# An attention and gated FFN block on eight cores: Wq loaded ahead of x5, Q tiles earlier, SP's first loads held back, the last output block in two halves

## The chip, the cores and the metric

The kernel runs on the 8 cores of one Trainium2 chip, each core on its own 1024 rows of the sequence. The metric is the device time of the slowest core in microseconds, as the median over runs. TensorE is called PE, VectorE DVE, ScalarE ACT, GpSimd POOL and SyncE SP.

## The reference

For x of 8192 rows by 2048 features, with 16 heads of 128:

```python
xn = layernorm(x)                                  # no scale or bias, eps 1e-5
q, k, v = xn @ Wq.T, xn @ Wk.T, xn @ Wv.T          # split into 16 heads
s = 30 * tanh((q @ k.T) / sqrt(128) / 30)
s = where(j <= i and i - j < 1024, s, -max)        # causal, window of 1024
attn = softmax(s) @ v @ Wo.T
g = silu(xn @ (sign(W) * mean(abs(W), axis=1)).T + bias)
out = x + attn * g
```

## The kernel before

**Tiling.** A core loads a slab of 2048 rows of x: its own 1024 rows and the 1024 before them, as 16 blocks x0 to x15 of 128 rows (1 MB each in float32). x0 to x7 are its own rows, since `x_row` starts at row 1024. The work on heads runs in 8 groups of two heads (g = 0 to 7). Each group has 20 projection tiles of 128x512 outputs: 8 of K, 8 of V, 4 of Q. While group g is projected, PE also does the scores and values of group g-1 (`attention`). Then come 32 tiles of the FFN and 32 tiles of the output projection (n = 0 to 31, block `ob` of 512 columns by row block `tc`), each with its elementwise work on DVE and a store.

**The head.** In group 0 everything still waits for x. DVE takes the statistics of a block (lines 552 to 560), POOL computes the inverse deviation (`pow`, L248) and writes the normalised block in bf16 in two halves (`xn_tm`, L254), PE transposes it (`x_transpose`, L345, 16 matmuls against the identity) and ACT copies the transposed block from PSUM to `xn_fm` (`x_evict`, L491). `xn_tm` has 4 buffers and `xbuf` 6.

**The order of PE in the head** is written out by hand. Two transposed blocks come first; then tile T is followed by the transposes of block T+3, T0 by those of x2 and x3 (`follow0`). `block0` says what a tile is: T0 and T1 are V of own rows 0 to 511 (they need x0 to x3), T2 and T3 K of the same rows, T4 and T5 V of own rows 512 to 1023 (T5 needs x7), T6 and T7 K of those, T8 to T11 the four Q tiles, T12 to T19 the V and K tiles of the 1024 rows before. PE works in the order of the program, so it waits for a block's transposes also where the next tile doesn't read that block. The idle matmuls of L328 ahead of everything keep PE busy until x0 comes.

**The queues.** x and all weights are loaded from POOL (L235, L230), the weights with a cast from float32 to bf16, so a weight tile of 1 MB in the chip's memory is read as 2 MB. The order of issue at the start is x0, x1, Wv, x2, x3, Wk, x4, x5; then a further block of x behind each normalised one, and Wq behind the second. `xn_done` counts two for each normalised block. SP issues at its start a 256 KB load of the bias (L171) and a 512 KB load of FFN weights for their row means (`nat_load(0)`, L180); `nat_load(1)` waits for `abs_row`, which DVE sends in group 1. ACT loads the identity. At the end SP stores each output tile (L221) when DVE has written it.

**The end.** For each output tile DVE multiplies PSUM with the gate into `om` (L673), adds x into `out_st` (L678), and SP stores 256 KB. PSUM has two banks for these tiles, used in turn.

The lines on which the order hangs:

```python
    def follow0(T):
        if T == 0:
            return (2, 3)
        return (T + 3,) if T <= 12 else ()
...
            if t == 1:
                load(w_q(0), wq[0])
```

Of the kernel before, what the change touches and what calls it, by code (L numbers as in the profile page):

```python
# [25 lines left out]
NXR = 8  # L26
NY = 10
# [11 lines left out]
def build_nc():  # L39
# [98 lines left out]
    def w_q(g):  # L138
        return 3 * g + 2
# [4 lines left out]
    def w_o(ob, half):  # L144
        return 32 + 2 * ob + half
# [10 lines left out]
    def w_half(n):  # L156
        return wring[:, n % NW].rearrange("p (a b) -> p a b", b=512)
# [10 lines left out]
        return (t * 128 + 1024) % SLAB  # L168

    def prog_sync(e):  # L170
        e.dma_start(out=bias0[:], in_=biasb[:, 0:512]).then_inc(R["bias_ld"][0], 16)  # L171
        def alpha_load(ob):
            row = means[32 * ob:32 * ob + 32].rearrange("p b -> (p b)")
            e.dma_start(out=alpha[ob][:], in_=row.partition_broadcast(128)).then_inc(R["alpha_ld"][ob], 16)

        def nat_load(k):

            if k >= 1:
                e.wait_ge(S["abs_row"], k)
            e.dma_start(out=nat[:], in_=wfr.rearrange("(p b) d -> b p d", b=16)[  # L180
                k // 2, :, (k % 2) * 1024:(k % 2) * 1024 + 1024]).then_inc(R["nat_ld"][0], 16)

        for U in range(32):
            if U < 28:

                k = 5 * (U // 4) + (0 if U % 4 == 0 else U % 4 + 1)
                if k < 32:
                    nat_load(k)
                if U % 4 == 0 and k + 1 < 32:
                    nat_load(k + 1)  # L190
            e.wait_ge(S["norm_done"], U + 1)
# [12 lines left out]
            if U == 27:

                for ob in range(1, 4):
                    alpha_load(ob)
                for ob in range(1, 4):
                    e.dma_start(out=bias_sb[:, ob - 1], in_=biasb[:, ob * 512:ob * 512 + 512]).then_inc(
                        R["bias_ld"][ob], 16)  # L210
        def xr_load(n):
            ob, tc = n // 8, n % 8
            e.dma_start(out=xr[:, n % NXR], in_=xs[1024 + tc * 128:1024 + tc * 128 + 128,
                                                   ob * 512:ob * 512 + 512]).then_inc(R["xr_ld"][n % NXR], 16)

        for n in range(NXR):
            xr_load(n)
        for n in range(32):
            ob, tc = n // 8, n % 8
            e.wait_ge(S["out_done"], n + 1)  # L220
            e.dma_start(out=y[tc * 128:tc * 128 + 128, ob * 512:ob * 512 + 512],  # L221
                        in_=out_st[n % NY][:]).then_inc(R["y_st"][n % NY], 16)
            if n + NXR < 32:
                xr_load(n + NXR)
        for i in range(NY):
            e.wait_ge(R["y_st"][i], 16 * ((32 - i + NY - 1) // NY))

    def prog_gpsimd(e):
        def load(n, src):
            e.dma_start(out=w_tile(n), in_=src.rearrange("p a b -> p (a b)")).then_inc(R["w_ld"][n % NW], 16)  # L230
# [3 lines left out]
        def x_load(t):  # L234
            e.dma_start(out=xbuf[t % NXB][:], in_=xs[x_row(t):x_row(t) + 128, :]).then_inc(R["x_ld"][t % NXB], 16)  # L235
# [5 lines left out]
        x_load(3)  # L241
        load(w_k(0), wk[0])
        x_load(4)
        x_load(5)
        e.wait_ge(S["half_set"], 1)
        for t in range(16):
            e.wait_ge(S["x_mv"], t + 1)
            e.tensor_tensor(mv[:, t, 3:4], mv[:, t, 5:6], mhalf[:], ALU.pow).then_inc(S["x_rstd"], 1)  # L248
            e.wait_ge(S["x_rstd"], t + 1)
            if t >= NXT:  # L250
                e.wait_ge(S["xtr_mm"], 2 * (t - NXT + 1))
            for half in range(2):
                c = slice(1024 * half, 1024 * half + 1024)
                e.tensor_scalar(xn_tm[:, t % NXT, c], xbuf[t % NXB][:, c], mv[:, t, 4:5], mv[:, t, 3:4],  # L254
                                ALU.add, ALU.mult).then_inc(S["xn_done"], 1)
            if t + NXB < 16:
                e.wait_ge(S["xn_done"], 2 * (t + 1))
                x_load(t + NXB)
            if t == 1:
                load(w_q(0), wq[0])  # L260
            if t == 12:
                load(w_k(1), wk[1])
            if t == 14:
                load(w_v(1), wv[1])
# [56 lines left out]
    def prog_tensor(e):  # L321
# [103 lines left out]
        for T in range(20):  # L425
            if T == 0:
                e.wait_ge(R["w_ld"][w_v(0) % NW], w_val(w_v(0)))
            if T == 2:
                e.wait_ge(R["w_ld"][w_k(0) % NW], w_val(w_k(0)))
            if T == 8:  # L430
                e.wait_ge(R["w_ld"][w_q(0) % NW], w_val(w_q(0)))
            a, i = block0(T)
            if a is None:
                q_tile(0, T, i % 2, i // 2)
            elif i < 2:

                e.wait_ge(S["xev"], 8 * a + 4 * i + 4)
                v_tile(0, T, 2 * ((a + 2) % 4) + i)
            else:
                k_tile(0, T, i - 2, (a + 2) % 4)  # L440
            for t in follow0(T):
                x_transpose(t)
        for g in range(1, NG):
# [23 lines left out]
                m.then_inc(S["proj_mm"], 1)  # L467
                attention(7, 8 * ob + tc)
        e.wait_ge(S["o_tr"], 16 * 32)
        for n in range(32):  # L470
            ob, tc = n // 8, n % 8
            T = T_out(n)
            bank_free(T)
            if tc == 0:
                for half in range(2):
                    e.wait_ge(R["w_ld"][w_o(ob, half) % NW], w_val(w_o(ob, half)))
            for dk in range(16):
                m = e.matmul(pr_ps[:, T % 2], o_fm[:, dk, tc * 128:tc * 128 + 128],  # L478
                             w_half(w_o(ob, dk // 8))[:, dk % 8], start=(dk == 0), stop=(dk == 15))
            m.then_inc(S["proj_mm"], 1)  # L480

    def prog_scalar(e):
# [27 lines left out]
            x_evict(t)  # L510
        for T in range(20):
            e.wait_ge(S["proj_mm"], T + 1)
            a, i = block0(T)
            if a is None:
                oc, qb = i % 2, i // 2
                e.copy(q_fm[0][:, oc, qb * 512:qb * 512 + 512], pr_ps[:, T % 2]).then_inc(S["ev_act"], 1)
            elif i < 2:
                j = 2 * ((a + 2) % 4) + i
                e.copy(v_aug[0][:, 2 * j:2 * j + 2, :, 0:128],
                       pr_ps[:, T % 2].rearrange("p (c h d) -> p c h d", c=2, h=2)).then_inc(S["ev_act"], 1)  # L520
            else:
                nb = (a + 2) % 4
                e.copy(k_fm[0][:, i - 2, nb * 512:nb * 512 + 512], pr_ps[:, T % 2]).then_inc(S["ev_act"], 1)
            for t in follow0(T):
                x_evict(t)
                if t == 8:

                    e.dma_start(out=tri[:], in_=trih).then_inc(S["const_ld"], 16)
                    e.dma_start(out=vcol_sb[:], in_=vcol).then_inc(S["const_ld"], 16)
# [19 lines left out]
    def prog_vector(e):  # L549
# [113 lines left out]
                if ob < 3 and tc in (3, 6):  # L663
                    signs(ob + 1, tc // 6)
        gate(31)
        for n in range(32):
            ob, tc = n // 8, n % 8
            T = T_out(n)
            e.wait_ge(S["proj_mm"], T + 1)
            e.wait_ge(S["z_done"], n + 1)  # L670
            if n >= 2:
                e.wait_ge(S["out_done"], n - 1)
            e.tensor_tensor(om[:, n % 2], pr_ps[:, T % 2], zview(tc, ob), ALU.mult).then_inc(S["ev_dve"], 1)  # L673
            e.wait_ge(R["xr_ld"][n % NXR], 16 * (n // NXR + 1))
            if n >= NY:
                e.wait_ge(R["y_st"][n % NY], 16 * (n // NY))
            e.wait_ge(S["ev_dve"], T - 19)
            e.tensor_tensor(out_st[n % NY][:], om[:, n % 2], xr[:, n % NXR], ALU.add).then_inc(S["out_done"], 1)  # L678

    with contextlib.ExitStack() as stack:  # L680
        S = {name: stack.enter_context(nc.semaphore(name)) for name in SEMS}
# [55 lines left out]
```

## Time and profile before

| | |
|---|---|
| median of 3 runs | 960.98 us (960.9 to 961.58) |
| the profiled execution | 960.75 us |
| its span, slowest core (core 3) | 959.2 us |
| spans of the other cores | 957.4 to 959.0 us |
| PE busy | 935.0 us, 97% of the span |
| DVE, ACT, POOL busy | 346.2, 355.3, 127.5 us |
| granted PE clock, mean | 0.988 |
| chain that ended last | PE 94%, DMA 3%, DVE 1%, POOL 1% |

Busy time says how long an engine had an instruction in work. The chain is followed back from the last instruction to what released each step; its shares say which engine or transfer set the end. The granted clock is TensorE's, as a share of 2.4 GHz.

### The profile page before, as it was taken

Reading aid. Unit: us, or ns where it says so; the run is one execution under the profiler, and the core shown is the slowest. Engines: PE = TensorE matmul, PEld = TensorE weight load, DVE = VectorE, ACT = ScalarE, POOL = GpSimd, SP = SyncE. Lnnn points to the kernel's source line nnn. Section 1 sums busy time; section 2 is a strip of 40 time slices with the busy share of each in tenths; the row PEclk is TensorE's granted clock in tenths of the full one; section 3 lists DMA queues with packets and bytes.
Section 4 is the critical chain, followed back from the end, with each engine's and each line's share of the span. In section 5 each row is a group of like instructions: output and inputs, shape, how many; then the busy total and the mean of one; then the engine's idle time right before and its main releaser. Section 6 shows DMA issues by size and latency. Waiting matters only on the chain.

```text
span 959.2 us, 16272 instructions; the slowest of 8 cores (957.4 to 959.2 us)
## 1 busy us (share of the span) xinstructions
PE 935.0 (97%) x6428; PEld 572.0 (60%) x6428; DVE 346.2 (36%) x747; ACT 355.3 (37%) x374; POOL 127.5 (13%) x145
## 2 busy tenths in 40 slices
PE   5799999999999999999999999999999999999997
PEld 2566647755865785586568558756854554444443
DVE  2673023323332333333333323332424455344443
ACT  1355144435434442444354354434426562100000
POOL 4576000000000000000000000000003343510000
PEclk7799999999999999999999999999999999999999
DMA  8996094261434316144441625333044627569972
GB/s 231 270 319 140 1 153 74 55 117 48 74 72 94 73 37 114 48 94 72 77 89 29 107 59 100 69 76 63 17 78 99 96 33 159 88 101 225 231 201 77
DMA packets 41098, 99.72 MB, mean 104 GB/s; under 512 B 20416, under 2 KB 20544, under 8 KB 33856
## 3 DMA queue, kind: packets, MB, share of 16 engines
q0 software_dynamic: 8064, 58.72, 32.8%
q1 hardware_dynamic: 32528, 39.86, 16.2%
q8 instruction: 52, 0.85, 0.4%
q14 instruction: 22, 0.18, 0.1%
q10 hardware_dynamic: 432, 0.10, 0.0%
HBM read 128.03 MB, written 8.40 MB: 142 GB/s over the span
## 4 chain that ended last, share of the span: by engine, by line
PE 94%; DMA 3%; DVE 1%; POOL 1%; issue 0%; ACT 0%; DVEq 0%; POOLq 0%; ACTq 0%
PE pr_ps L353 23%; PE pr_ps L363 23%; PE pr_ps L478 12%; PE pr_ps L372 12%; PE pr_ps L465 11%; PE o_ps L407 7%; PE s_ps L392 5%; DMA xbuf<-xs 3%; PE s_ps L395 1%; PE s_ps L345 1%; DVE stats L554 0%; POOL xn_tm L254 0%; POOL xbuf L235 0%; DVE wring L580 0%; ACT xn_fm L491 0%
## 5 line engine op out<-in xcount | busy, mean ns | idle before, releaser
L500 ACT ACTIVATE s_ps<-s_ps 128x1024 f32<-128x1024 f32 x144 | 145.2, 1008 | 350.5 <-PE s_ps L392 206.4
L363 PE MATMUL pr_ps<-wring,xn_fm 128*128 128x256 bf16 x2048 | 238.3, 276 | 4.4 <-ACT xn_fm L491 4.4
L353 PE MATMUL pr_ps<-xn_fm,wring 128*128 128x512 bf16 x1024 | 231.0, 379 | 0.0
L363 PEld LDWEIGHTS pr_ps<-wring,xn_fm 128*128 128x128 bf16 x2048 | 201.5, 99 | 36.9 <-issue 4.9
L353 PEld LDWEIGHTS pr_ps<-xn_fm,wring 128*128 128x128 bf16 x1024 | 99.2, 98 | 111.6
L506 ACT ACTIVATE ebuf<-s_ps 128x1024 bf16<-128x1024 f32 x144 | 147.5, 1024 | 21.5 <-ACT s_ps L500 1.3
L372 PE MATMUL pr_ps<-xn_fm,wring 128*128 128x512 bf16 x512 | 114.6, 379 | 0.0
L465 PE MATMUL pr_ps<-wring,xn_fm 128*128 128x512 bf16 x512 | 113.9, 379 | 0.5 <-DVE wring L580 0.5
L478 PE MATMUL pr_ps<-wring,o_fm 128*128 128x512 bf16 x512 | 110.7, 379 | 0.0
L622 DVE CAST k_fm<-pr_ps 128x512 bf16<-128x512 f32 x56 | 38.7, 692 | 177.1 <-PE pr_ps L353 177.1
L625 DVE CAST v_aug<-pr_ps 128x512 bf16<-128x512 f32 x56 | 38.7, 692 | 144.8 <-PE pr_ps L363 144.8
L478 PEld LDWEIGHTS pr_ps<-wring,o_fm 128*128 128x128 bf16 x512 | 50.1, 98 | 60.4
L465 PEld LDWEIGHTS pr_ps<-wring,xn_fm 128*128 128x128 bf16 x512 | 49.8, 98 | 58.7 <-issue 0.9
L372 PEld LDWEIGHTS pr_ps<-xn_fm,wring 128*128 128x128 bf16 x512 | 49.6, 98 | 57.8
L392 PE MATMUL s_ps<-q_fm,k_fm 128*128 128x512 bf16 (+3 forms) x288 | 80.7, 344 | 0.0
L407 PEld LDWEIGHTS o_ps<-v_aug,ebuf 128*128 128x128 bf16 x1152 | 68.0, 97 | 6.7 <-issue 0.3
L407 PE MATMUL o_ps<-v_aug,ebuf 128*128 128x129 bf16 x1152 | 70.6, 219 | 0.0
L554 DVE BATCH_NORM_STATS2 stats<-xbuf 128x6 f32<-128x512 f32 x64 | 39.6, 681 | 30.4 <-DMA xbuf<-xs 29.9
L673 DVE TENSOR_TENSOR om<-pr_ps,xn_fm 128x512 f32<-128x512 f32 x32 | 22.1, 692 | 60.5 <-PE pr_ps L478 60.5
L629 DVE CAST q_fm<-pr_ps 128x512 bf16<-128x512 f32 x28 | 19.4, 692 | 66.7 <-PE pr_ps L372 66.7
L659 DVE TENSOR_TENSOR ubuf<-pr_ps,alpha 128x512 f32<-128x512 f32 x32 | 22.1, 691 | 59.0 <-PE pr_ps L465 58.9
L296 POOL TENSOR_TENSOR ubuf<-ubuf,bias_sb 128x512 f32<-128x512 f32 x24 | 35.9, 1497 | 54.0 <-DVE ubuf L659 54.0
(46 smaller groups left out, 446.8 us busy)
## 6 DMA issues: line engine op xcount, KB each, us to landing
nat<-wfr SPq DMA_DIRECT2D x32, 512.0 KB, 5.8
xbuf<-xs POOLq DMA_DIRECT2D x16, 1024.0 KB, 19.5
wring<-wv POOLq DMA_DIRECT2D x8, 1024.0 KB, 10.5
wring<-wk POOLq DMA_DIRECT2D x8, 1024.0 KB, 10.4
wring<-wq POOLq DMA_DIRECT2D x8, 1024.0 KB, 10.8
wring<-wf POOLq DMA_DIRECT2D x8, 1024.0 KB, 10.1
wring<-wo POOLq DMA_DIRECT2D x8, 1024.0 KB, 14.9
xr<-xs SPq DMA_DIRECT2D x32, 256.0 KB, 9.6
```

The lines of the kernel that those rows point to most:

```text
L353: m = e.matmul(pr_ps[:, T % 2], w[:, dk, oc * 128:oc * 128 + 128], xn_fm[:, dk, nb * 512:nb * 512 + 512], start=(dk == 0), stop=(dk == 15))
L363: m = e.matmul(pr_ps[:, T % 2, c * 256:c * 256 + 256], xn_fm[:, dk, rows:rows + 128], w[:, dk], start=(dk == 0), stop=(dk == 15))
L372: m = e.matmul(pr_ps[:, T % 2], w[:, dk, oc * 128:oc * 128 + 128], xn_fm[:, dk, 1024 + nb * 512:1024 + nb * 512 + 512], start=(dk == 0), s ...
L392: m = e.matmul(bank[:, 0:cut], k_fm[p][:, h, (kc + s) * 128:(kc + s + 1) * 128], q_fm[p][:, h, q0:q0 + cut], start=True, stop=True)
L407: m = e.matmul(o_ps[:, j, 0:129], ebuf[:, 9 * qB + slot_of(c), j * 128:j * 128 + 128], v_aug[p][:, 4 * qB + c, h, 0:129], start=(c == j), ...
L465: m = e.matmul(pr_ps[:, T % 2], xn_fm[:, dk, 1024 + tc * 128:1024 + tc * 128 + 128], w_half(w_f(ob, dk // 8))[:, dk % 8], start=(dk == 0), ...
L478: m = e.matmul(pr_ps[:, T % 2], o_fm[:, dk, tc * 128:tc * 128 + 128], w_half(w_o(ob, dk // 8))[:, dk % 8], start=(dk == 0), stop=(dk == 15))
L500: e.activation(s_ps[:, b:b + 2], s_ps[:, b:b + 2], AF.Tanh, scale=float(SCALE / CAP)).then_inc(S["tanh_done"], 1)
L506: e.activation(ebuf[:, 2 * k:2 * k + 2], s_ps[:, b:b + 2], AF.Exp, scale=float(CAP)).then_inc(S["exp_done"], 1)
L554: m = e.bn_stats(stats[:, t % 2, 6 * c:6 * c + 6], xbuf[t % NXB][:, 512 * c:512 * c + 512])
L622: m = e.tensor_copy(k_fm[p][:, oc, nb * 512:nb * 512 + 512], pr_ps[:, T % 2])
L625: m = e.tensor_copy(v_aug[p][:, 2 * j:2 * j + 2, :, 0:128], pr_ps[:, T % 2].rearrange("p (c h d) -> p c h d", c=2, h=2))
```

## The change

The change has four parts. On POOL the load of Wq for group 0 is issued ahead of x5, no longer behind the second normalised block. On PE, and with it on ACT, the tiles of group 0 are taken in another order, by a table `FIRST`: the two Q tiles of own rows 0 to 511 come as T4 and T5, those of rows 512 to 1023 as T10 and T11. SP waits for `xn_done` 24, that is until x11 is normalised, before its first load. The last output tile (n = 31) is split into two halves of 256 columns, n = 31 and 32, on PE, DVE and SP.

```diff
-    def block0(T):
-        if 8 <= T < 12:
-            return None, T - 8
-        return ((T if T < 8 else T - 4) // 4), T % 4
+    FIRST = ("v", "v", "k", "k", "q", "q", "v", "v", "k", "k", "q", "q")
+    def tile0(T):
+        if T >= 12:
+            return ("v" if T % 4 < 2 else "k"), 2 + (T - 12) // 4, T % 2
+        n = FIRST[:T].count(FIRST[T])
+        return FIRST[T], n // 2, n % 2
...
+    def out_block(n):
+        if n < 31:
+            return n // 8, n % 8, 0, 512
+        return 3, 7, 256 * (n - 31), 256 * (n - 30)
...
     def prog_sync(e):
+        e.wait_ge(S["xn_done"], 24)
         e.dma_start(out=bias0[:], in_=biasb[:, 0:512]).then_inc(R["bias_ld"][0], 16)
...
-        for n in range(32):
-            ob, tc = n // 8, n % 8
+        for n in range(33):
+            ob, tc, c0, c1 = out_block(n)
             e.wait_ge(S["out_done"], n + 1)
-            e.dma_start(out=y[tc * 128:tc * 128 + 128, ob * 512:ob * 512 + 512],
-                        in_=out_st[n % NY][:]).then_inc(R["y_st"][n % NY], 16)
+            e.dma_start(out=y[tc * 128:tc * 128 + 128, ob * 512 + c0:ob * 512 + c1],
+                        in_=out_st[n % NY][:, c0:c1]).then_inc(R["y_st"][n % NY], 16)
...
         x_load(4)
+        load(w_q(0), wq[0])
         x_load(5)
...
-            if t == 1:
-                load(w_q(0), wq[0])
...
-            if T == 8:
+            if T == 4:
                 e.wait_ge(R["w_ld"][w_q(0) % NW], w_val(w_q(0)))
...
-                m = e.matmul(pr_ps[:, T % 2], o_fm[:, dk, tc * 128:tc * 128 + 128],
-                             w_half(w_o(ob, dk // 8))[:, dk % 8], start=(dk == 0), stop=(dk == 15))
+                m = e.matmul(pr_ps[:, T % 2, c0:c1], o_fm[:, dk, tc * 128:tc * 128 + 128],
+                             w_half(w_o(ob, dk // 8))[:, dk % 8, c0:c1], start=(dk == 0), stop=(dk == 15))
...
-            e.tensor_tensor(om[:, n % 2], pr_ps[:, T % 2], zview(tc, ob), ALU.mult).then_inc(S["ev_dve"], 1)
+            e.tensor_tensor(om[:, n % 2, c0:c1], pr_ps[:, T % 2, c0:c1], zview(tc, ob)[:, c0:c1], ALU.mult).then_inc(S["ev_dve"], 1)
...
-            e.tensor_tensor(out_st[n % NY][:], om[:, n % 2], xr[:, n % NXR], ALU.add).then_inc(S["out_done"], 1)
+            e.tensor_tensor(out_st[n % NY][:, c0:c1], om[:, n % 2, c0:c1], xr[:, x % NXR, c0:c1], ALU.add).then_inc(S["out_done"], 1)
```

**POOL at the start of the program, before.** The names xbuf_43 to xbuf_48 are the buffers of x0 to x5.

```order
6 L235 DMA xbuf_43<-xs 128x2048
7 L235 DMA xbuf_44<-xs 128x2048
8 L230 DMA wring<-wv 128x4096
9 L235 DMA xbuf_45<-xs 128x2048
10 L235 DMA xbuf_46<-xs 128x2048
11 L230 DMA wring<-wk 128x4096
12 L235 DMA xbuf_47<-xs 128x2048
13 L235 DMA xbuf_48<-xs 128x2048
14 L248 TENSOR_TENSOR mv<-mv,mhalf 128x1
```

**The same place in the changed kernel:**

```order
11 L242 DMA wring<-wk 128x4096
12 L247 DMA xbuf_47<-xs 128x2048
13 L242 DMA wring<-wq 128x4096
14 L247 DMA xbuf_48<-xs 128x2048
15 L261 TENSOR_TENSOR mv<-mv,mhalf 128x1 [waits half_set,x_mv]
```

The load of Wq, which stood as row 20 behind the second refill of x, now stands between x4 and x5.

**PE in group 0, before, from tile T2 to tile T8.** Rows of L345 are transposes, of L363 V tiles, of L353 K tiles, of L372 Q tiles.

```order
7 L353 MATMUL pr_ps<-xn_fm,wring 128x512 x16
8 L345 MATMUL s_ps<-ident,xn_tm 128x128 x16
9 L353 MATMUL pr_ps<-xn_fm,wring 128x512 x16
10 L345 MATMUL s_ps<-ident,xn_tm 128x128 x16
11 L363 MATMUL pr_ps<-wring,xn_fm 128x256 x32
12 L345 MATMUL s_ps<-ident,xn_tm 128x128 x16
13 L363 MATMUL pr_ps<-wring,xn_fm 128x256 x32
14 L345 MATMUL s_ps<-ident,xn_tm 128x128 x16
15 L353 MATMUL pr_ps<-xn_fm,wring 128x512 x16
```

**The same place in the changed kernel** (L356 transposes, L374 V, L364 K, L383 Q):

```order
7 L364 MATMUL pr_ps<-xn_fm,wring 128x512 x16
8 L356 MATMUL s_ps<-ident,xn_tm 128x128 x16
9 L364 MATMUL pr_ps<-xn_fm,wring 128x512 x16
10 L356 MATMUL s_ps<-ident,xn_tm 128x128 x16
11 L383 MATMUL pr_ps<-xn_fm,wring 128x512 x16
12 L356 MATMUL s_ps<-ident,xn_tm 128x128 x16
13 L383 MATMUL pr_ps<-xn_fm,wring 128x512 x16
14 L356 MATMUL s_ps<-ident,xn_tm 128x128 x16
15 L374 MATMUL pr_ps<-wring,xn_fm 128x256 x32
```

T4 and T5 are Q tiles now, and the V tiles that need x7 come two places later; the transposes stand where they stood, x5's behind T2.

## Rows read from the trace of the kernel before

**Rows 1.** The page: its first line, and the shares of the chain.

```profile
span 959.2 us, 16272 instructions; the slowest of 8 cores (957.4 to 959.2 us)
...
PE 94%; DMA 3%; DVE 1%; POOL 1%; issue 0%; ACT 0%; DVEq 0%; POOLq 0%; ACTq 0%
```

**Rows 2.** The chain in order of time to 140 us: start, duration, what.

```profile
44.63 3.45 PE pr_ps L353 x16
...
48.98 3.45 PE pr_ps L353 x16
...
64.12 3.45 PE pr_ps L353 x16
...
90.20 3.49 PE pr_ps L363 x32
```

**Rows 3.** The timeline of PE: core 3 (T0, T1, T5), core 0 (T1), core 7 (T0).

```profile
25.44 6.41 PE L363 MATMUL pr_ps<-wring,xn_fm 128*128 128x256 bf16 x32 [1.25 <-ACT xn_fm L491]
...
37.49 5.32 PE L363 MATMUL pr_ps<-wring,xn_fm 128*128 128x256 bf16 x32 [1.25 <-ACT xn_fm L491]
...
59.58 3.65 PE L363 MATMUL pr_ps<-wring,xn_fm 128*128 128x256 bf16 x32 [1.87 <-ACT xn_fm L491]
...
38.04 5.88 PE L363 MATMUL pr_ps<-wring,xn_fm 128*128 128x256 bf16 x32 [1.25 <-ACT xn_fm L491]
...
25.60 6.55 PE L363 MATMUL pr_ps<-wring,xn_fm 128*128 128x256 bf16 x32 [1.25 <-ACT xn_fm L491]
```

**Rows 4.** The timeline of DVE, core 3: statistics of x0, x4, x8; two small operations.

```profile
12.31 2.47 DVE L554 BATCH_NORM_STATS2 stats<-xbuf 128x6 f32<-128x512 f32 x4 [10.59 <-DMA xbuf<-xs]
...
15.26 0.15 DVE L559 TENSOR_SCALAR mv<-mv 128x1 f32<-128x1 f32 x1
...
37.39 2.47 DVE L554 BATCH_NORM_STATS2 stats<-xbuf 128x6 f32<-128x512 f32 x4 [6.35 <-DMA xbuf<-xs]
...
55.84 2.47 DVE L554 BATCH_NORM_STATS2 stats<-xbuf 128x6 f32<-128x512 f32 x4 [5.63 <-DMA xbuf<-xs]
```

**Rows 5.** DMA issues: x4; x4 and x5; Wq (119 us); the last store.

```profile
xbuf<-xs POOLq DMA_DIRECT2D x1, 1024.0 KB, 32.4
...
xbuf<-xs POOLq DMA_DIRECT2D x2, 1024.0 KB, 33.5
...
wring<-wq POOLq DMA_DIRECT2D x1, 1024.0 KB, 10.9
...
y<-out_st SPq DMA_DIRECT2D x1, 256.0 KB, 2.7
```

**Rows 6.** The timeline of POOL: issues of x0/x1 and x4/x5, xn_tm of x4 and x5, Wq.

```profile
1.60 1.23 POOL L235 DMA_DIRECT2D xbuf<-xs  x2 [0.45 <-issue]
...
4.89 1.10 POOL L235 DMA_DIRECT2D xbuf<-xs  x2
...
41.52 2.37 POOL L254 TENSOR_SCALAR xn_tm<-xbuf,mv 128x1024 bf16<-128x1024 f32 x2 [0.24 <-POOL mv L248]
...
45.85 2.37 POOL L254 TENSOR_SCALAR xn_tm<-xbuf,mv 128x1024 bf16<-128x1024 f32 x2 [0.24 <-POOL mv L248]
...
119.43 0.58 POOL L230 DMA_DIRECT2D wring<-wq  x1 [31.62 <-PE pr_ps L353]
```

**Rows 7.** Windows, core 3: busy by engine, then granted clock, DMA share, GB/s.

```profile
14.00:25.40 11.40, 4.05 (x32) 3.10 (x32) 4.83 (x14) 4.05 (x4) 7.58 (x9) 0.50 1.01 257
...
38.00:41.30 3.30, 3.30 (x17) 2.26 (x16) 2.76 (x8) 0.00 (x0) 0.56 (x1) 0.50 1.00 325
...
57.70:59.60 1.90, 0.03 (x2) 0.05 (x2) 1.69 (x7) 1.63 (x2) 0.77 (x2) 1.00 1.11 349
...
121.00:121.50 0.50, 0.50 (x4) 0.20 (x2) 0.00 (x0) 0.00 (x0) 0.08 (x1) 1.00 0.00 0
```

**Rows 8.** DMA queues from 3.6 to 10 us: packets, MB, share of 16 engines.

```profile
q1 hardware_dynamic: 173, 0.55, 44.8%
```

**Rows 9.** The timeline of DVE, core 3: the last operation of the kernel.

```profile
955.09 0.69 DVE L678 TENSOR_TENSOR out_st<-om,xr 128x512 f32<-128x512 f32 x1
```

More of the change, by code:

```diff
@@ L225, in prog_sync @@
         for i in range(NY):
-            e.wait_ge(R["y_st"][i], 16 * ((32 - i + NY - 1) // NY))
+            e.wait_ge(R["y_st"][i], 16 * ((33 - i + NY - 1) // NY))
     def prog_gpsimd(e):
@@ L429, in prog_tensor @@
                 e.wait_ge(R["w_ld"][w_k(0) % NW], w_val(w_k(0)))
-            if T == 8:
+            if T == 4:
                 e.wait_ge(R["w_ld"][w_q(0) % NW], w_val(w_q(0)))
[L432 to L435, printed above, removed]
+            kind, a, i = tile0(T)
+            if kind == "q":
+                q_tile(0, T, i, a)
+            elif kind == "v":
                 e.wait_ge(S["xev"], 8 * a + 4 * i + 4)
@@ L439, in prog_tensor @@
             else:
-                k_tile(0, T, i - 2, (a + 2) % 4)
+                k_tile(0, T, i, (a + 2) % 4)
             for t in follow0(T):
@@ L469, in prog_tensor @@
         e.wait_ge(S["o_tr"], 16 * 32)
-        for n in range(32):
-            ob, tc = n // 8, n % 8
+        for n in range(33):
+            ob, tc, c0, c1 = out_block(n)
             T = T_out(n)
@@ L512, in prog_scalar @@
             e.wait_ge(S["proj_mm"], T + 1)
[L513 to L518, printed above, removed]
+            kind, a, i = tile0(T)
+            nb = (a + 2) % 4
+            if kind == "q":
+                e.copy(q_fm[0][:, i, a * 512:a * 512 + 512], pr_ps[:, T % 2]).then_inc(S["ev_act"], 1)
+            elif kind == "v":
+                j = 2 * nb + i
                 e.copy(v_aug[0][:, 2 * j:2 * j + 2, :, 0:128],
@@ L521, in prog_scalar @@
             else:
-                nb = (a + 2) % 4
-                e.copy(k_fm[0][:, i - 2, nb * 512:nb * 512 + 512], pr_ps[:, T % 2]).then_inc(S["ev_act"], 1)
+                e.copy(k_fm[0][:, i, nb * 512:nb * 512 + 512], pr_ps[:, T % 2]).then_inc(S["ev_act"], 1)
             for t in follow0(T):
@@ L665, in prog_vector @@
         gate(31)
-        for n in range(32):
-            ob, tc = n // 8, n % 8
+        for n in range(33):
+            ob, tc, c0, c1 = out_block(n)
             T = T_out(n)
             e.wait_ge(S["proj_mm"], T + 1)
-            e.wait_ge(S["z_done"], n + 1)
+            e.wait_ge(S["z_done"], min(n, 31) + 1)
             if n >= 2:
                 e.wait_ge(S["out_done"], n - 1)
-            e.tensor_tensor(om[:, n % 2], pr_ps[:, T % 2], zview(tc, ob), ALU.mult).then_inc(S["ev_dve"], 1)
-            e.wait_ge(R["xr_ld"][n % NXR], 16 * (n // NXR + 1))
+            e.tensor_tensor(om[:, n % 2, c0:c1], pr_ps[:, T % 2, c0:c1], zview(tc, ob)[:, c0:c1], ALU.mult).then_inc(S["ev_dve"], 1)
+            x = min(n, 31)
+            e.wait_ge(R["xr_ld"][x % NXR], 16 * (x // NXR + 1))
             if n >= NY:
```

## The prediction

> **What bounds the kernel now.** I read the page first: the chain that ended last is PE for 94% and DMA for 3%, and the cores end between 957.4 and 959.2 us [rows 1]. Those 3% lie in one place: the chain in order of time waits for x until T2 begins at 44.63, and after that it is PE with hardly a gap [rows 2]. So a change can gain only where PE stands still or runs at its low clock in the first 60 us, and behind the last matmul. I then read the head tile by tile, with T0 to T19 the projection tiles of group 0 and x0 to x15 the row blocks.
>
> PE's order there is fixed: behind T1 stand the transposes of x4, behind T2 those of x5, behind T3 those of x6. A tile therefore waits for the block in front of it even if it doesn't read it. T0 starts at 25.44, T1 at 37.49, T2 at 44.63, T3 at 48.98, T5 at 59.58 after a wait of 1.87 for ScalarE's copy of x7, T6 at 64.12 [rows 2, 3]. Behind T6 the chain has no wait of PE in the rest of group 0.
>
> Two more facts carry the forecast. First, GpSimd's queue delivers what it was given in the order of issue. VectorE's statistics start where a block lands: x0 at 12.31, x4 at 37.39, x8 at 55.84, each after a wait for the DMA [rows 4]. Between x4 and x8 the queue brings x5, x6, x7, Wq and x8: four blocks of 1 MB and a weight, which is read as 2 MB, in 18.45 us. That makes about 3.1 us for a block and 6.2 for a weight. x4 and x5 were issued at 4.89 and about 5.45 [rows 6] and take 32.4 and 34.6 us (the median over both is 33.5 [rows 5]), so they land at 37.3 and 40.05.
>
> Second, the granted clock. It was 0.50 from 14.0 to 25.4, in which PE ran only transposes, and it was 0.50 again from 38.0 to 41.3, right behind the stretch from the end of T0 (31.8) to the start of T1 (37.49), in which PE had again only transposes to run. The wait ahead of T5 left it at 1.00 [rows 3, 7]. 0.50 is the 1.2 GHz level, 1.00 the 2.4.
>
> **The change, part by part.** I name a delay of the end with a plus.
>
> *SP's loads held back.* bias (256 KB) and the first nat block (512 KB) no longer run in the first 9 us. SP's next instruction behind them is a nat load that waits for VectorE's work in group 1, so nothing is late behind the new wait. They go out when x11 is normalised. In the timeline POOL takes a block every 4.33 us (41.52 and 45.85 [rows 6]), so that is six blocks after x5's 45.85 and its 2.37, near 74 us, and can delay only x14 and x15, by up to 2.4 us. x15 is issued behind x9, near 66, lands at most 12 later, needs 7.3 more to be transposed, and its transposes stand behind T12, which ends at 93.7 [rows 2]: free. What comes back at the start: x0's issue is at 1.60 [rows 6]. GpSimd's queue needs about 2.0 us to its first byte on an idle machine (issue at 119.43, no byte until 121.5 [rows 6, 7]), so x0 could start at 3.6; between 3.6 and 10 us SP's queue held 44.8% of the 16 engines, 2.9 us [rows 8]. The other way: Wq at 119.43 took 10.9 us alone [rows 5], less 6.2 plus 3.1 gives 7.8 for a block of x, so x0 would land at 9.4, its statistics start at 9.5, 2.8 earlier. Bounds: 2.3, the 0.79 MB at 338 GB/s (1.05 MB in 3.1 us), or even 1.6 if the slow first microseconds come from eight cores starting at once and only two thirds of SP's bytes count; at most 3.6, if what Wq took besides its start and its bytes (10.9 - 2.0 - 6.2 = 2.7) were 1.9 for x0, as for the last store (2.7 less 0.8 for 256 KB). I take 2.8. x0 to x4, and so T0, T1 and T2, all come 2.8 earlier: T2 at 41.8, ending at 45.3. T1, from 34.7, takes 5.3 to 5.9 us at a low clock [rows 3], so it ends before x4 is ready.
>
> The Trainium skill, page "DMA: Bandwidth & Descriptors", section on the anatomy of one DMA, prices a transfer at about 2.0 us plus its bytes at 436 GB/s. By that, the 0.79 MB would have cost 1.8 us and the whole forecast would come out 1.0 us later. [...]
>
> *Wq ahead of x5.* One DMA issue of 0.55 us (half of the 1.10 of two [rows 6]) moves on POOL from behind the second block to about 5.4 us, where POOL has nothing to do until x0's statistics are there: free. In the stream it puts 6.2 us in front of x5, x6 and x7. x5 lands at 40.05 + 6.2 - 2.8 = 43.45. From landing to the tile behind it x4 took 44.63 - 37.3 = 7.33 (statistics, pow, normalising, transposes), so T3, which needs x5 only because its transposes stand in front, starts at 50.8. PE has nothing between 45.3 and 50.8 but x5's transposes, 5.5 us in place of none before.
>
> *Q tiles at T4 and T5.* Wq lands at 34.5 + 6.2 = 40.7, well before T4. POOL's 4.33 us for a block and PE's 4.35 for a tile (3.45) with its transposes (0.90), T2 to T3 [rows 2], are the same pace. So T4 is at 55.1, T5 at 59.5, T6 at 63.8; the wait of 1.87 for x7's copy is gone, since V of that half comes at T6 and T7. Against 64.12 that is -0.3. Two V tiles (3.49 each [rows 2]) stand behind T6 where two 3.45 tiles stood: +0.1.
>
> *The clock in the new gap.* What it costs is not in the trace at this place. The nearest rows are T0 and T1, V tiles that start after such gaps: T0 takes 6.41 us on core 3 and 6.55 on core 7, T1 5.32 on core 3 and 5.88 on core 0, against 3.65 for T5 at full clock [rows 3]. That is 1.7 to 2.9 us lost on a tile that met the low clock. The low end would be nothing, if the clock held. The stretch before T1 is 5.7 us with two blocks' transposes in it and let the clock fall; the new one is 5.5 us with one block's, so I expect a fall on every core. The time is that of the slowest of eight cores, which lie within 1.8 us, so I take nearly the top: +2.7. POOL no longer sets the pace behind a late T3, so all of it reaches the end: T6 at 66.5.
>
> *The last block in halves.* PE pays 0.04 more (32 matmuls of 256 columns take 3.49 where 16 of 512 take 3.45). Behind it om and out_st take 0.69 each for 512 columns [rows 9]. With a fixed part of some 0.15 us, which is what the one-column operations on mv take [rows 4], 256 columns take 0.42, so 0.54 is saved. The last store takes 2.7 us to landing [rows 5]; its 256 KB at 338 GB/s are 0.8 of that, so the half saves 0.4. The first half's two DVE operations (0.9 us) fit into the second half's matmuls (1.75). Sum -0.9. Bounds: -0.5 if the store's time is all latency, -1.1 if the two operations halve exactly.
>
> *Sum.* -0.3 + 0.1 + 2.7 - 0.9 = +1.6. The profiled execution took 960.75 us (its span 959.2), the median of the runs shown is 960.98. I add to the median: **962.6 us**. 0.2% (1.9 us) is about what a measurement of this kernel can tell from no change, so this counts as no change, near its upper edge, which is at 962.9.
>
> **Rivals.**
>
> *SP's loads give back less, and the loss shows.* If x0 comes only 1.6 to 2.3 earlier (the bounds above), T3 is later by 0.5 to 1.2 and the same sum gives 963.1 to 963.8. It decides below about 2.5 us. For it: 0.79 MB are no more than that at the rate of a block of x. Against it: the share of the engines that SP's queue holds [rows 8]. Chance 0.26. The time by the price of the Trainium skill's page on DMA named above, 963.6, lies here.
>
> *The clock holds in the gap.* x5's transposes lie in it, and the gap ahead of T5 did not drop it. Then the sum is -1.1: 959.9, and up to 960.6 with a return of 2.3. Against it is the stretch before T1. Chance 0.12.
>
> *Wq doesn't delay x5.* If the queue could bring x5 beside Wq, everything would move by 2.8 and T6 come at about 59.2: 955.3. The order of landings speaks against it. Chance 0.04.
>
> *The hold does nothing.* If x0 lands at 12.2 as before, T3 is at 53.6 and the time 965.4. Chance 0.04.
>
> **How the numbers follow.** The forecast has 0.54, with its own range from 961.4 (a clock cost of 1.7) to 963.3. A third of it lies above 962.9. Slower by over 0.2%: 0.16 of the forecast, 0.22 of the first rival, 0.04 of the last, so 0.42. Faster by over 0.2% (below 959.1): the fourth case and a little of the clock case, 0.06. Within: 0.52. The range that leaves out the two last rivals and the ends of the two others is 960.1 to 963.8.
>
> **What would show it.** In the changed profile: no SP queue before 70 us and x0's statistics starting at 9.4 to 9.8 on the slowest core; T2 near 41.8; x5's statistics starting near 43.5; PE idle but for x5's transposes from 45.3 to 50.8; the granted clock at 0.50 in that gap and in T3, with T3 taking 5.2 to 6.4 us in place of 3.6; no wait ahead of T5 or T7; T6 near 66.5 on the slowest core; om and out_st at 0.42 in the last pair. A T3 at 3.6 us, or x5's statistics before 42 us, would prove the forecast wrong; T6 later than 67 would favour the first rival.

## The result and the profile after

| | before | changed kernel |
|---|---|---|
| median beside each other, 9 runs each | 961.21 us | 963.67 us |
| ratio | | 1.0025, 95% interval 1.0016 to 1.0033 |
| the profiled execution | 960.75 us | 964.1 us |
| spans of the cores | 957.4 to 959.2 us | 960.5 to 962.5 us |

The change makes the kernel 2.5 us slower, a quarter of a per cent. In the last set of experiments the same kernel came to 962.73 against 960.74, ratio 1.0018 (1.0009 to 1.0028), so 1.7 to 2.0 us slower. The forecast of 962.6 us, 1.6 more than before, has the right sign, and the measured time lies in the wider range, 960.1 to 963.8. As a difference to the kernel before it is too low, by 0.9 us in the one set and by 0.1 to 0.4 in the other, and 963.67 lies where the first rival was priced. Some executions of every kernel run slower with one die at a lower clock; all ratios are of undisturbed executions alone, medians are over all, and of the experiments' profiles one, that of filled_gap, had its second die disturbed, so its rows are taken from cores 0 to 3.

The first view is the page of the changed kernel: its first line and the shares of the chain. DMA's share has risen from 3% [rows 1] to 4%; those of PE, DVE and POOL are as before.

```profile
span 962.5 us, 16316 instructions; the slowest of 8 cores (960.5 to 962.5 us)
...
PE 94%; DMA 4%; POOL 1%; DVE 1%; issue 0%; DVEq 0%; POOLq 0%
```

The chain in order of time, core 7 (start, duration, what), shows where: it now waits for a block of x until 45.6 us, and this block is x5, not x4. T3 starts at 53.70, T6 at 68.78. Before, T3 was at 48.98 and T6 at 64.12 [rows 2].

```profile
5.92 39.64 DMA xbuf<-xs
...
46.07 2.48 DVE stats L564 x4
...
50.18 2.38 POOL xn_tm L267 x2
...
53.70 5.49 PE pr_ps L364 x16
59.19 0.89 PE s_ps L356 x16
60.09 3.45 PE pr_ps L383 x16
...
68.78 3.49 PE pr_ps L374 x32
```

The timeline of DVE on the same core has the statistics of x0, x2, x4 and x5 (start, duration, what it waited for in brackets). It answers to [rows 4].

```profile
9.50 2.47 DVE L564 BATCH_NORM_STATS2 stats<-xbuf 128x6 f32<-128x512 f32 x4 [7.77 <-DMA xbuf<-xs]
...
23.53 2.47 DVE L564 BATCH_NORM_STATS2 stats<-xbuf 128x6 f32<-128x512 f32 x4 [7.67 <-DMA xbuf<-xs]
...
36.50 2.47 DVE L564 BATCH_NORM_STATS2 stats<-xbuf 128x6 f32<-128x512 f32 x4 [6.70 <-DMA xbuf<-xs]
...
46.07 2.47 DVE L564 BATCH_NORM_STATS2 stats<-xbuf 128x6 f32<-128x512 f32 x4 [6.41 <-DMA xbuf<-xs]
```

The timeline of PE around the new gap, core 7, answers to [rows 3]:

```profile
43.58 3.62 PE L364 MATMUL pr_ps<-xn_fm,wring 128*128 128x512 bf16 x16
51.52 1.01 PE L356 MATMUL s_ps<-ident,xn_tm 128*128 128x128 bf16 x8 [4.32 <-POOL xn_tm L267]
52.69 1.01 PE L356 MATMUL s_ps<-ident,xn_tm 128*128 128x128 bf16 x8 [0.16 <-POOL xn_tm L267]
53.50 5.70 PE L364 MATMUL pr_ps<-xn_fm,wring 128*128 128x512 bf16 x16
```

And the windows over it (length, busy time of PE, PEld, DVE, ACT, POOL, then the granted clock, the DMA share and GB/s), which answer to [rows 7]:

```profile
44.00:47.20 3.20, 3.19 (x15) 1.27 (x13) 1.13 (x2) 0.84 (x1) 0.12 (x1) 1.00 0.96 312
47.20:51.00 3.80, 0.00 (x0) 0.00 (x0) 3.37 (x9) 0.59 (x1) 1.38 (x2) 0.98 1.01 326
51.00:57.60 6.60, 5.92 (x26) 3.08 (x27) 5.41 (x14) 2.02 (x2) 5.22 (x7) 0.50 1.02 349
57.60:70.00 12.40, 12.40 (x100) 7.64 (x99) 11.04 (x28) 6.86 (x9) 10.38 (x12) 1.00 1.00 328
```

T2 ends at 47.2, PE has no matmul until 51.5, the granted clock is 0.98 until 51.0 and then 0.50, the 1.2 GHz level, to 57.6, that is through x5's transposes and most of T3, which takes 5.70 us in place of 3.62. In the timeline of PE there is no wait ahead of T5 or T7 on any core. The end of the kernel is as forecast: in DVE's timeline om takes 0.42 and out_st 0.43 us for 256 columns against 0.69 [rows 9], and the last two stores of 128 KB land 1.8 us after their issue on core 7 (1.8 to 2.2 over the cores), against 2.7 on core 3 before [rows 5] (2.1 to 2.7 over the cores).

```profile
959.08 0.42 DVE L683 TENSOR_TENSOR om<-pr_ps,xn_fm 128x256 f32<-128x256 f32 x1 [0.80 <-PE pr_ps L489]
959.61 0.43 DVE L689 TENSOR_TENSOR out_st<-om,xr 128x256 f32<-128x256 f32 x1
```

### The profile page after: what moved, and what is told of

It reads as the page before. It is cut to its first block, busy times and chain, and to the rows that moved or that the text cites. A ratio compares the mean times of both kernels' runs of the same rounds, so it can differ in the third digit from the quotient of the medians.

```text
span 962.5 us, 16316 instructions; the slowest of 8 cores (960.5 to 962.5 us)
## 1 busy us (share of the span) xinstructions
PE 937.9 (97%) x6444; PEld 574.8 (60%) x6444; DVE 345.6 (36%) x749; ACT 355.6 (37%) x374; POOL 127.5 (13%) x145
## 4 chain that ended last, share of the span: by engine, by line
PE 94%; DMA 4%; POOL 1%; DVE 1%; issue 0%; DVEq 0%; POOLq 0%
PE pr_ps L364 23%; PE pr_ps L374 23%; PE pr_ps L489 11%; PE pr_ps L383 11%; PE pr_ps L476 11%; PE o_ps L418 7%; PE s_ps L403 5%; DMA xbuf<-xs 4%; PE s_ps L406 1%; PE s_ps L356 1%; DVE stats L564 0%; POOL xbuf L247 0%; POOL xn_tm L267 0%; DVE wring L590 0%; POOL wring L242 0%
## 5 line engine op out<-in xcount | busy, mean ns | idle before, releaser
L374 PE MATMUL pr_ps<-wring,xn_fm 128*128 128x256 bf16 x2048 | 237.9, 275 | 2.5 <-ACT xn_fm L502 2.5
L364 PE MATMUL pr_ps<-xn_fm,wring 128*128 128x512 bf16 x1024 | 233.0, 381 | 0.0
L374 PEld LDWEIGHTS pr_ps<-wring,xn_fm 128*128 128x128 bf16 x2048 | 201.4, 99 | 34.7 <-issue 3.0
L364 PEld LDWEIGHTS pr_ps<-xn_fm,wring 128*128 128x128 bf16 x1024 | 99.8, 98 | 113.2 <-issue 2.8
L383 PE MATMUL pr_ps<-xn_fm,wring 128*128 128x512 bf16 x512 | 114.6, 379 | 0.0
L489 PE MATMUL pr_ps<-wring,o_fm 128*128 128x512 bf16 (+1 forms) x528 | 110.7, 373 | 0.0
L383 PEld LDWEIGHTS pr_ps<-xn_fm,wring 128*128 128x128 bf16 x512 | 49.6, 98 | 57.8
L683 DVE TENSOR_TENSOR om<-pr_ps,xn_fm 128x512 f32<-128x512 f32 (+1 forms) x33 | 22.3, 675 | 59.7 <-PE pr_ps L489 59.7
## 6 DMA issues: line engine op xcount, KB each, us to landing
wring<-wq POOLq DMA_DIRECT2D x8, 1024.0 KB, 10.9
```

The lines of the kernel that those rows point to most:

```text
L364: m = e.matmul(pr_ps[:, T % 2], w[:, dk, oc * 128:oc * 128 + 128], xn_fm[:, dk, nb * 512:nb * 512 + 512], start=(dk == 0), stop=(dk == 15))
L374: m = e.matmul(pr_ps[:, T % 2, c * 256:c * 256 + 256], xn_fm[:, dk, rows:rows + 128], w[:, dk], start=(dk == 0), stop=(dk == 15))
L383: m = e.matmul(pr_ps[:, T % 2], w[:, dk, oc * 128:oc * 128 + 128], xn_fm[:, dk, 1024 + nb * 512:1024 + nb * 512 + 512], start=(dk == 0), s ...
L489: m = e.matmul(pr_ps[:, T % 2, c0:c1], o_fm[:, dk, tc * 128:tc * 128 + 128], w_half(w_o(ob, dk // 8))[:, dk % 8, c0:c1], start=(dk == 0), ...
```

## The experiments

The theory after the result: Wq ahead of x5 makes x5 late, the transposes of x5 stand in front of T3, and the empty stretch drops the clock; SP's hold gives part of this back, the halved last tile a little. The rivals: SP's hold itself does something else than was thought; the Q tiles are the loss; the clock's part is made up behind T3. Each kernel was timed in five rounds beside the kernel before, which had 960.84 us in the first set, 960.93 in the second and 960.74 in the third. Below, "on the mean of the cores" is the mean over all eight of the start of a block's statistics.

### Each part alone

**hold_only**: the kernel before with SP's wait.

```diff
     def prog_sync(e):
+        e.wait_ge(S["xn_done"], 24)
```

> The kernel before with the one edit that SP waits for x11 before its first load. Theory: in the changed kernel x0 came 2.9 us earlier but x4 only 0.9 to 1.5 on most cores, so the hold is worth about 1.3 us to the stream of x: here x4's statistics start near 36.2, T2 and all behind it come 1.3 earlier, 959.9 us. If the Wq load issued ahead of x5 is what slowed Wv (x1's to x2's statistics 10.3 us there, 8.9 before), that stretch is back at 8.9 here, the hold gives all of 2.8 and the time is 958.4. If the hold itself does it, the stretch is 10.3 here too.

958.95 us, ratio 0.9981 (0.9972 to 0.9990): 1.9 us faster. x0 comes 2.8 earlier on the mean of the cores (8.95 for 11.73), x2 1.7 (22.38 for 24.12), x4 2.05 (35.02 for 37.07). The time lies between the two that were expected. The stretch from x1's to x2's statistics is long here too, 10.45 us on core 2 where both blocks were waited for, against 8.96 before. On the mean of the cores it is 10.1 here, 9.1 before and 9.2 in no_hold (below), which issues Wq ahead of x5 and has no hold. So the long stretch comes with the hold and not with the issue of Wq.

The DMA queues of one core show how x0's landing overstates the return. The first two rows are the kernel before, core 7: SP's queue from 2 to 5 us, and the software queue (all of POOL's loads) from the start to 12.4 us, where x0 lands. The columns are packets, MB, share of the 16 engines.

```profile
q1 hardware_dynamic: 184, 0.46, 74.0%
...
q0 software_dynamic: 254, 1.92, 47.3%
```

The changed kernel, core 7: the software queue from 2 to 5 us, and from the start to 9.4 us, where x0 lands there.

```profile
q0 software_dynamic: 24, 0.20, 53.8%
...
q0 software_dynamic: 205, 1.55, 66.0%
```

Of SP's 0.79 MB, 0.46 moved before 5 us, where the software queue without them moves only 0.20. And at x0's landing the software queue of the kernel before was 0.37 MB further on than the changed one's at its own: while the last of x0 was late, x1 and Wv were already on their way. At 338 GB/s those are, as an estimate, 1.1 us that x0 gains and the stream doesn't. From the start to 35 us the software queue has moved 7.47 MB on core 7 before and 8.00 in hold_only. The difference of 0.53 MB is two thirds of SP's 0.79, and 1.6 us at that rate.

**tail_only**: the kernel before with the last tile in two halves on PE, DVE and SP, each loop as here:

```diff
-        for n in range(32):
-            ob, tc = n // 8, n % 8
+        for n in range(33):
+            ob, tc, c0, c1 = out_block(n)
```

> The kernel before with the last output tile in halves and nothing else. Theory: 0.54 us less on VectorE, 0.4 less in the last store, 0.04 more on TensorE: 0.9 less, 960.3 us. Rival: the half store has the same latency as the whole one, 0.5 less, 960.7; nothing, if the first half's store holds up the second's.

960.34 us, ratio 0.9994 (0.9985 to 1.0003), so 0.5 us less, and by itself not clear of nothing. hold_tail below holds it against hold_only: 0.9966 (0.9954 to 0.9979) against 0.9981 (0.9972 to 0.9990), 1.4 us less, but these are two sets of runs and the intervals overlap. The forecast 0.9 lies between the two. The traces show about 0.27 us saved on each of the two DVE operations (0.42 or 0.43 us on all eight cores for 0.69); the store of a half lands in 1.8 to 2.3 us where that of the whole took 2.1 to 2.7, so what it saves differs from core to core.

**no_hold**: the changed kernel without SP's wait.

```diff
     def prog_sync(e):
-        e.wait_ge(S["xn_done"], 24)
```

> The changed kernel with SP's two loads at the start again. Theory (the hold is worth 1.3 us here too): x4's statistics near 37.4, x5's near 47.1, T3 and the end 1.3 later, 965.0 us. If the hold is worth its 2.8: 966.5. If nothing: 963.7. T3 long (over 4.6 us) on every core at any rate, as the gap ahead of it stays.

965.11 us, ratio 1.0044 (1.0032 to 1.0056). T3 takes 4.09 to 5.58 us on the eight cores, so over 4.6 on six of them and shorter on two, where every core was expected. Beside the changed kernel's 1.0025 and 1.0018 the hold is worth 1.8 to 2.5 us here too. Without its hold the change loses about 4.2 us.

**filled_gap**: the changed kernel with idle matmuls in the gap.

```diff
             for t in follow0(T):
+                if T == 2:
+                    idle_run(18)
                 x_transpose(t)
```

> The changed kernel with 18 idle matmuls (zeros, into the unused PSUM of the values, 3.9 us) between T2 and the transposes of x5: they take the place of idle time and change no output. Theory (the empty gap lets the clock fall, and T3 at half clock costs the end about 2 us on the slowest core): granted clock 1.00 throughout, T3 3.6 us on all cores, 961.7 us. Rival (T3 is late for its data alone and the clock's part is made up behind it): T3 short but T6 where it was, 963.7. Slower, if the 18 matmuls reach past x5's arrival.

961.58 us, ratio 1.0007 (0.9998 to 1.0016). The timeline of PE on core 1:

```profile
42.72 3.62 PE L364 MATMUL pr_ps<-xn_fm,wring 128*128 128x512 bf16 x16
46.17 4.05 PE L339 MATMUL o_ps<-q_fm 128*128 128x512 bf16 x18
50.55 0.61 PE L356 MATMUL s_ps<-ident,xn_tm 128*128 128x128 bf16 x8 [0.33 <-POOL xn_tm L267]
51.73 0.61 PE L356 MATMUL s_ps<-ident,xn_tm 128*128 128x128 bf16 x8 [0.57 <-POOL xn_tm L267]
52.17 3.62 PE L364 MATMUL pr_ps<-xn_fm,wring 128*128 128x512 bf16 x16
...
65.21 3.66 PE L374 MATMUL pr_ps<-wring,xn_fm 128*128 128x256 bf16 x32
```

and the windows over the filled gap, same core, granted clock third from the end:

```profile
47.00:52.00 5.00, 4.10 (x28) 2.04 (x27) 4.58 (x13) 0.76 (x2) 2.92 (x3) 1.00 0.99 346
```

The clock stays at 2.4 GHz, T3 takes 3.62 us, and each half of x5's transposes takes 0.61 us and not 1.01. The kernel is 1.1 to 1.7 us faster than the changed one by the ratios, whose intervals touch or overlap. The traces settle it without the time: from the start of x5's statistics to T6 this kernel takes 20.1 us on each of cores 0 to 3 (on core 1 from 45.10 to 65.21), and the changed one 21.0 to 22.6 over the cores of its two profiles, 21.8 on the mean. So wherever x5 arrives, the low clock costs T6 about 1.7 us on the mean and 2.5 at most, and it is not made up behind T3.

### The order of tiles and loads

**wq_first_only**: hold_tail (below) with Wq's load ahead of x5 and the tiles in the old order.

```diff
         x_load(4)
+        load(w_q(0), wq[0])
         x_load(5)
...
-            if t == 1:
-                load(w_q(0), wq[0])
```

> hold_tail (957.6 us) with Wq's load ahead of x5 and the tiles in the old order. It parts the two moves of the change. Theory (Wq ahead of x5 opens the gap behind T2 and drops the clock; the Q tiles only save the wait of 1.87 us for x7): T3 near 52.5 at half clock, the wait ahead of T5 still there, 963.7 + 1.8 = 965.5 us. If the early Q tiles were the loss: near 957.6.

965.01 us, ratio 1.0042 (1.0029 to 1.0055). On core 4 T3 has the long gap and the low clock ahead of it, and T5 again waits for the copy of x7:

```profile
50.97 1.01 PE L351 MATMUL s_ps<-ident,xn_tm 128*128 128x128 bf16 x8 [5.02 <-POOL xn_tm L262]
52.15 1.01 PE L351 MATMUL s_ps<-ident,xn_tm 128*128 128x128 bf16 x8 [0.17 <-POOL xn_tm L262]
52.95 5.09 PE L359 MATMUL pr_ps<-xn_fm,wring 128*128 128x512 bf16 x16
...
65.19 3.65 PE L369 MATMUL pr_ps<-wring,xn_fm 128*128 128x256 bf16 x32 [1.86 <-ACT xn_fm L497]
```

So the two moves of the change part. Wq ahead of x5 costs, the early Q tiles earn: against hold_tail, timed in another set, the load costs 7.3 us (1.0042 against 0.9966), and the Q tiles give back 2.3 (1.0018 in the same set).

**hold_tail**: the kernel before with the edits of hold_only and of tail_only.

> The kernel before with the two harmless parts, SP's wait and the last tile in halves. Alone they gave 1.9 and 0.5 us. If they add: 958.4 us.

957.56 us, ratio 0.9966 (0.9954 to 0.9979): 3.3 us faster than the kernel before, 0.8 more than expected; as the two parts alone are known to about 0.9 us each, this doesn't show more than that they add.

**wq_late**: the changed kernel with Wq's load back behind x7's; Q tiles, hold and tail stay.

```diff
-        load(w_q(0), wq[0])
         x_load(5)
...
+            if t == 1:
+                load(w_q(0), wq[0])
```

> The changed kernel with Wq's load back behind x7's; Q tiles at T4 and T5, hold and tail stay. Theory (the loss is only that Wq stands ahead of x5): x5 lands near 38, T3 follows T2 at once, Wq lands near 50.8 when T4 is due at 51, the 1.87 us wait ahead of T5 is gone, but T6 then waits for x8: about 1 us better than hold and tail alone, 957.5 us. Rival (the Q tiles themselves cost, as Wq comes late): a wait ahead of T4, the clock falls, 959 or more.

957.28 us, ratio 0.9962 (0.9949 to 0.9974). As expected T3 follows T2 at once on all cores and there is no wait for Wq's sake of more than 0.8 us ahead of T4 or T5. T6 starts at 60.1 to 61.2, where hold_tail has it at 61.0 to 62.2; the time is the same within the intervals. Ahead of T6 PE now waits for GpSimd's x8, so that T6 starts 0.4 to 1.4 us behind the pace of 4.35 us for a tile, and the early Q tiles give nothing here that can be measured in the time. This is the change without its one bad step, and it is 5.4 to 6.1 us below the changed kernel by the ratios.

**x5_later**: the changed kernel with the transposes elsewhere; Wq is still ahead of x5.

```diff
     def follow0(T):
         if T == 0:
             return (2, 3)
-        return (T + 3,) if T <= 12 else ()
+        if T == 1:
+            return (4,)
+        return (T + 1,) if 4 <= T <= 14 else ()
```

> The changed kernel with another place for the transposes: none behind T2 and T3, x5's behind T4, then block T+1 behind tile T up to x15 behind T14. Wq is still issued ahead of x5. Theory (what the change loses is that T3, T4 and T5 stand behind transposes which they don't read): T2 to T5 run without a gap from 41.7 or so, x5 (normalised near 51) is ready when T4 ends near 52.2, T6 starts near 57.5 with two transposes still to do, in all 5 us ahead of the kernel before, plus the tail: 955.5 us, clock 1.00 from T2 on. Rival (the head is bound by POOL's pace of 4.33 us for a block, or by the loads, so the wait only moves to T7 or T8): 958 to 961 us.

957.44 us, ratio 0.9966 (0.9953 to 0.9978). x5's statistics start as late as ever, 44.4 on the mean of the cores, and it costs nothing that can be measured beside wq_late, since T2 to T5 run without a gap. So x5's late landing alone is no loss; it is one only with x5's transposes in front of T3. The expected 955.5 missed: T6 started at 57.2 to 58.0 as expected, and T7 then waited 1.87 us for the copy of x7, as T5 had in the kernel before. I had left that wait out; the rival had the wait at T7, and its 958 to 961 us was too high. The timeline of PE on core 3 has T2 with T3, and T7:

```profile
41.81 7.07 PE L366 MATMUL pr_ps<-xn_fm,wring 128*128 128x512 bf16 x32
...
63.82 3.65 PE L376 MATMUL pr_ps<-wring,xn_fm 128*128 128x256 bf16 x32 [1.87 <-ACT xn_fm L504]
```

**x5_later_no_hold**: x5_later without SP's wait, as in no_hold.

> The same without SP's wait. If all of the hold's worth goes through the start of T2, it is 1.5 to 2 us slower than with the wait: 957.2 us. If SP's loads cost nothing once PE has other tiles to do: the same 955.5.

959.91 us, ratio 0.9990 (0.9981 to 1.0000), 2.3 us slower than with the hold, where 1.5 to 2 was expected; the expected 957.2 missed because it stood on the 955.5 of x5_later. T2 starts at 43.2 to 45.2 us here and at 41.6 to 42.5 with the hold, 1.8 earlier on the mean, so most of the hold's worth at least goes through the start of T2.

**x5_later_split** and **hold_tail_split**: x5_later and hold_tail, and a V tile waits for each of its two row blocks only ahead of the 16 matmuls that read it.

```diff
             for c in range(2):
                 rows = (2 * j + c) * 128
+                if copies:
+                    e.wait_ge(S["xev"], copies - 2 * (1 - c))
                 for dk in range(16):
...
-                e.wait_ge(S["xev"], 8 * a + 4 * i + 4)
-                v_tile(0, T, 2 * ((a + 2) % 4) + i)
+                v_tile(0, T, 2 * ((a + 2) % 4) + i, 8 * a + 4 * i + 4)
```

> x5_later (957.4 us) with one more edit: a V tile waits for the copies of each of its two row blocks ahead of the 16 matmuls that read it, and no longer for both ahead of all 32. In x5_later T7 waits 1.87 us for the copy of x7, while its first 16 matmuls read x6 only. Theory: the first half (1.75 us) covers that wait, T8 and the end come 1.7 earlier, 955.7 us. Rival (another block is late behind it, x8 for T8): 956.5 to 957.4.

> hold_tail (957.6 us) with the same split wait. T5's wait of 1.87 for x7 goes, but T6 stands behind x8's transposes, ready only about 1 us earlier than T6 starts now: 956.7 us. If x8 is no limit: 955.8.

957.34 us, ratio 0.9960 (0.9946 to 0.9974), and 957.19, 0.9963 (0.9950 to 0.9976). Neither is faster than its kernel without the split by more than the intervals. hold_tail_split missed its 956.7 by 0.5 us: T5's wait is gone, but T6 starts at 60.4 to 61.5, only about 0.6 earlier than in hold_tail. x5_later_split missed too: 955.7 was expected. The wait ahead of T7 is gone (T7 takes 3.83 and no longer stands 1.87 behind). But T1 ends earlier with the same edit, and x4 is no earlier, so on some cores PE now stands nearly idle ahead of T2. On core 5, which ends last, the windows are:

```profile
38.60:42.80 4.20, 1.23 (x17) 1.10 (x17) 0.12 (x2) 1.60 (x2) 3.13 (x4) 0.95 0.96 285
42.80:46.20 3.40, 3.40 (x12) 1.30 (x10) 1.26 (x3) 1.01 (x1) 0.38 (x1) 0.56 1.00 330
46.20:50.00 3.80, 3.80 (x20) 1.74 (x18) 3.59 (x10) 0.59 (x1) 1.50 (x2) 1.00 0.98 332
```

PE is busy for 1.2 of 4.2 us, the clock falls, and T2 and T3 take 8.55 us together in place of 7.07. It is so on cores 0, 4 and 5, whose spans are 955.0, 955.2 and 955.8; on the other five it is not, and they end at 952.9 to 954.0. In these profiles the loss of the change itself has come back one tile earlier. A split from T6 on alone, which would leave T0 and T1 as they were, was not tried.

**after_again**: the changed kernel, unchanged, beside the others.

> The changed kernel once more, beside the others on one chip. In its profile x4's statistics started at 36.0 us on the mean of the cores, 1.0 later than in four other kernels with the same loads up to there (34.8 to 35.1). If that was this one execution, x4 is at 34.9 here and the time still 963.6, as the median is over many runs; if the changed kernel has it always, it is at 36.0 again.

962.73 us, ratio 1.0018 (1.0009 to 1.0028). x4 is at 35.3 on the mean of the cores, so most of the 36.0 in the first profile was that one execution. The expected 963.6 was 0.9 too high; the intervals of the two ratios overlap, and why the two sets differ was not found.

## Why the prediction was right or wrong

The sign was right, and so was the mechanism of the loss: x5 late, its transposes in front of T3, the clock down. The time, 963.67, lies above the forecast's own range (961.4 to 963.3), though by little: that range is 0.4 to 2.3 us more than 960.98, and the kernel measured 2.5 more than the one beside it, and 2.0 in the other set. Of the terms of the sum one was mis-sized clearly, the return of SP's hold, and it hid behind smaller errors both ways.

*SP's loads held back: the size was wrong.* "x0 to x4 all come 2.8 earlier" failed. x0 did (statistics at 8.3 to 9.5 for 11.0 to 12.5, and 9.50 on the slowest core, as the text asked), x4 did not: 1.0 on the mean of the cores in this profile, 1.8 to 2.3 in the nine others with the hold. The four profiles without it have x4 at 36.6 to 37.1 and these nine at 34.8 to 35.3, so 1.8 between the means. The whole is worth 1.9 us in time (hold_only). I had read x0's landing as the position of the stream, and the stream was further on than x0. The text's "if only two thirds of SP's bytes count", its bound of 1.6, is what the queue's bytes show, 0.53 of 0.79 MB; but not for the reason given there, eight cores starting at once: 0.46 MB moved before 5 us, when the software queue had little under way even without them (0.20 MB). That 2.8 was right for x0 is luck in part. The text worked it out from a Wq load that it calls alone, and the timeline of POOL has Wk and Wv issued 0.6 and 1.1 us behind it, so its 10.9 us may hold time that isn't its own.

The Trainium skill's page "DMA: Bandwidth & Descriptors", section "Anatomy of one DMA", prices a transfer by a fixed 2.0 us and its bytes at 436 GB/s. The estimate from that, 1.8 us for 0.79 MB, was nearer to the measured 1.9 than my 2.8. The rate is not that of these loads, as the windows over the gap above show 326 and 349 GB/s, and at 338 the same bytes would be 2.3 us; so that the estimate came out is a coincidence of fewer bytes that count and a higher rate.

*Wq ahead of x5: right, and somewhat more.* The 6.2 + 3.1 = 9.3 us from x4 to x5 are 9.7 here and 9.4 to 9.9 in the seven others with this order of loads. From x5's statistics to T3 it is 7.63 us on core 7, where x4's to T2 took 7.24 before, since the last half of the transposes runs at the low clock, 1.01 for 0.61. That the clock would be down in the gap was in the text; what that costs the transposes, 0.4 us, was not in the sum. So T3 is at 53.7 and not 50.8: on core 7 the hold's shortfall is 1.5 of it, the stream 0.3, the transposes 0.4, 0.4 is that core 7's x4 was later than core 3's already before, and 0.3 that the text let x5 land 2.75 us behind x4 (40.05 less 37.3) where its own stream has 3.1 for a block.

*The clock: right in kind, too high in size.* It fell on all eight cores. T3 took 4.25 to 5.70 us, so 0.6 to 2.1 are lost and not 2.7; with the transposes' 0.4 it is 2.5 on core 7, and T3's part is 1.5 on the mean of the cores. filled_gap puts it at 1.1 to 1.7 us on the whole kernel by the ratios, and at 1.7 on the mean at T6 by the traces. The 2.7 leant on T0, and T0 was a poor stand-in: on core 7 before, the granted clock was 0.50 from 25.6 to 31.0, for 5.4 of T0's 6.55 us, while T3 in the changed kernel began at 53.5 and had the clock back near 57.6, so it was low for 4.1 of its 5.70.

*The Q tiles: right.* No wait ahead of T5 or T7, and wq_first_only prices it at 2.3 us, where the text took 1.87 out. That holds with Wq ahead of x5; with Wq late they gave nothing measurable (wq_late beside hold_tail).

*The last tile in halves: right in DVE*, 0.42 and 0.43 us, with a store of 1.8 us on the slowest core. In the time it is 0.5 to 1.4 us where 0.9 was said, and no run measures it closer.

*The sum*, read on core 7, where T6 moved by 4.3 us: 4.3, and 0.1 for the V tiles behind it, less 0.9 for the tail are 3.5, and its span went from 959.0 to 962.5. That is 1.0 more than the medians moved: the profiled execution lies 0.4 above its median, and that of the kernel before 0.5 below its own.

*The rivals.* The clock did not hold, Wq did delay x5, and the hold did something. The first rival's time came, 963.1 to 963.8, and its heading was right, that SP's loads give back less. Its way was not: x0 was not late, the stream behind it was. The text's sign for it, T6 later than 67, came too, at 68.78; T2, at 43.58 and not 41.8, and x5's statistics, at 46.07 and not 43.5, were late already. That SP's queue moved nothing before 70 us was as said. Slower by over 0.2% had a chance of 0.42, and the runs leave it open: 1.0025 in one set, 1.0018 in the other.

## What to carry to other kernels

Before a load is moved ahead of another, look at what stands behind the one that becomes late in the program order of the engine that waits: tiles that don't need it wait as well, and moving its consumer by two places was here worth as much as moving the load back (957.44 and 957.28 us). An idle stretch on TensorE ahead of the critical tile can cost twice, once in time and once in clock: here, from the end of T2 at 47.2 to x5's transposes at 51.5, PE had nothing to run, and the low clock behind it cost about 1.7 us more. An edit that ends a tile earlier can open such a stretch where there was none. The landing of the first block said little here on what a competing queue costs the stream; compare the bytes that the queue has moved at a later time.

## What was not expected of the hardware

With SP's 0.79 MB out of the way the statistics of the first block start 2.8 us earlier on the mean of the cores, and those of the fifth 2.0. In between, the way from x1 to x2, a weight and a block, takes 10.45 us on core 2 of hold_only in place of 8.96. The bytes already moved at x0's landing (1.92 MB against 1.55 on core 7) are 1.1 us at 338 GB/s, most of that 1.5 by this estimate. Why x0 waits for its last packets while x1's are moved was not measured.
